# Self-attention: the normalising product on GpSimd, V's bias after it, V copied by ScalarE, the transpose back two slots later

**Trace summary.** How to read it: one execution, slowest core, us unless ns; L and a number is a source line. 1 busy time by engine, 2 the same in 40 slices (tenths; PEclk the granted TensorE clock), 3 DMA queues, 4 the chain that set the end, 5 groups by cost and what they waited for, 6 DMA issues and landing times. The chain is left out here.

```text
span 3227.9 us, 40008 instructions
## 1 busy us (share of the span) xinstructions
PE 2812.8 (87%) x15460; PEld 1676.6 (52%) x15460; DVE 1735.4 (54%) x2867; ACT 1024.8 (32%) x1328; POOL 500.1 (15%) x606
## 2 busy tenths in 40 slices
PE   7999976775798899699989999599999699996999
PEld 3444434443222322266668887355555577774655
DVE  5777766775888888433111111477776354542232
ACT  2444432332455555312112222144444122121110
POOL 2232222222111210000400000210100111210000
PEclk9999998988899999899989999799999799998999
DMA  6252411001011111210145553543422100000000
GB/s 97 34 67 34 50 25 46 23 23 38 32 34 49 49 36 34 75 59 14 52 136 182 183 191 127 78 52 46 55 33 23 56 2 1 2 0 30 19 13 20
DMA packets 152287, 171.11 MB, mean 53 GB/s; under 512 B 25020, under 2 KB 138812, under 8 KB 152124
## 3 DMA queue, kind: packets, MB, share of 16 engines
q1 hardware_dynamic: 147160, 154.56, 21.0%
q0 software_dynamic: 4992, 14.69, 1.5%
HBM read 88.70 MB, written 25.17 MB: 35 GB/s over the span
## 5 line engine op out<-in xcount | busy, mean ns | idle before, releaser
L884 DVE TENSOR_REDUCE a1Mx<-ps 128x2 f32<-128x1024 f32 x256 | 306.2, 1215 | 32.2 <-PE ps L718 29.0
L803 ACT ACTIVATE a1Pt<-ps 128x1024 f32<-128x1024 f32 x256 | 257.3, 1022 | 200.8 <-PE ps L696 200.2
L884 DVE TENSOR_REDUCE a2Mx<-ps 128x4 f32<-128x512 f32 (+2 forms) x192 | 196.7, 1041 | 52.1 <-PE ps L678 51.9
L884 DVE TENSOR_REDUCE a0Mx<-ps 128x4 f32<-128x512 f32 (+2 forms) x192 | 196.7, 1041 | 47.4 <-PE ps L678 46.0
L803 ACT ACTIVATE a0Pt<-ps 128x1024 f32<-128x1024 f32 (+1 forms) x192 | 164.0, 880 | 161.6 <-PE ps L701 160.0
L803 ACT ACTIVATE a2Pt<-ps 128x1024 f32<-128x1024 f32 (+1 forms) x192 | 164.1, 880 | 160.8 <-PE ps L678 160.8
L2038 PE MATMUL ps<-e_w,e_hT 128*128 128x256 f32 x768 | 172.2, 382 | 12.3 <-ACT e_hT L2065 12.3
L2065 ACT ACTIVATE e_hT<-ps,e_b 128x256 f32<-128x256 f32 x192 | 80.6, 471 | 301.4 <-PE ps L2029 301.4
L2029 PE MATMUL ps<-e_xsT,e_w 128*128 128x256 f32 x768 | 172.2, 383 | 2.5 <-DMA e_w<-L_ffn_W 2.5
L678 PE MATMUL ps<-mask_q,identb 128*128 128x128 bf16 (+2 forms) x704 | 174.2, 248 | 0.0
L2038 PEld LDWEIGHTS ps<-e_w,e_hT 128*128 128x128 f32 x768 | 143.9, 190 | 36.7 <-ACT e_hT L2065 18.1
(11 more groups left out here) (283 smaller groups left out, 5211.5 us busy)
## 6 DMA issues: line engine op xcount, KB each, us to landing
e_w<-L_ffn_W SPq DMA_DIRECT2D x48, 1024.0 KB, 7.5
a0Q<-a0parts SPq DMA_DIRECT2D x64, 128.0 KB, 4.1
a0K<-a0parts SPq DMA_DIRECT2D x64, 128.0 KB, 5.6
a1Q<-a1parts SPq DMA_DIRECT2D x128, 64.0 KB, 2.6
a1K<-a1parts SPq DMA_DIRECT2D x128, 64.0 KB, 2.6
a2Q<-a2parts SPq DMA_DIRECT2D x64, 128.0 KB, 3.9
a2K<-a2parts SPq DMA_DIRECT2D x64, 128.0 KB, 5.7
sorted_rows<-x0zeros SPq DMA_DIRECT2D x8, 768.0 KB, 3.6
```

The costliest lines, as they stand in the source:

```text
L803: nc.scalar.activation(to[:, hs[0]:hs[-1] + 1, 0:w], unit_view(bank, len(hs), w), ACT.Exp, scale=1.0 / math.sqrt(HD)).then_inc(A["exp_done ...
L884: nc.vector.reduce_max(cols, unit_view(bank, len(hs), w), AX.X).then_inc(A["max_done"], 1)
```

**Starting point.**

- median of 3 runs: 3234.2 us (3234.06 to 3242.08)
- profiled execution, its own time: 3229.53 us
- span of the trace: 3227.9 us
- TensorE busy: 2812.8 us (87%)
- VectorE busy: 1735.4 us (54%)
- ScalarE busy: 1024.8 us (32%)
- GpSimd busy: 500.1 us (15%)
- VectorE, row maxima of a1 / a2 / a0: 306.2 / 196.7 / 196.7 us
- ScalarE, exponentials of a1 / a2 / a0: 257.3 / 164.1 / 164.0 us

**Computes.**

```python
qkv = x @ qkv_w + qkv_b                    # a2 has no bias
logits = einsum('bqhd,bkhd->bhqk', q, k) * scale    # a0, a2: causal mask; a2: also a linear bias
att = softmax(logits, axis=-1)
out = einsum('bhqk,bkhd->bqhd', att, v).reshape(b, s, d)
return out @ out_w + out_b
```

**Change tried.** VectorE's `norm` now ends with the reciprocals. GpSimd multiplies and, where there is a bias, adds V's bias to the normalised rows. A new step `final`, at the fourth slot of groups 0 and 2, is the transpose back on VectorE. `joined` is held twice. ScalarE copies V out of PSUM with no bias. The V side steps stand four slots earlier, and the output side steps at slots (1, 1) and (1, 2) where they were at (0, 3) and (1, 1).

```diff
-                joined = sb(st, tag + "joined", [P, S])
+                joined = [sb(st, f"{tag}joined{i}", [P, S]) for i in range(2)]
...
                         if b + 1 < B:
-                            sides[1, 2] = ("v", b + 1, 0)
-                            sides[1, 3] = ("v", b + 1, 1)
+                            sides[0, 2] = ("v", b + 1, 0)
+                            sides[0, 3] = ("v", b + 1, 1)
                         if b:
-                            sides[0, 3] = ("out", b - 1, 0)
-                            sides[1, 1] = ("out", b - 1, 1)
+                            sides[1, 1] = ("out", b - 1, 0)
+                            sides[1, 2] = ("out", b - 1, 1)
...
                                 if kt == 1 and late >= 0:
                                     step("norm", late // 16, late // 4 % 4)
+                                if kt == 3 and g in (0, 2) and (b or g):
+                                    step("final", b - (g == 0), int(g == 0))
...
                     step("norm", B - 1, 3)
+                    step("final", B - 1, 1)
...
+                            elif kind == "norm":
+                                b, g = arg
+                                tt, rr, to = turned[:, g % 2, :], recip[:, g % 2, :], joined[g // 2]
+                                blocks = tt.rearrange("p (n c) -> p n c", c=32)
+                                half = to[:].rearrange("p (n c) -> p n c", c=32)[:, :, HD * (g % 2):HD * (g % 2) + HD]
+                                if g % 2 == 0 and b:
+                                    pool.wait_ge(A["ot_done"], 2 * b + g // 2 - 1)
+                                pool.wait_ge(A["recip_ready"], n)
+                                last = nc.gpsimd.tensor_tensor(
+                                    out=half, in0=blocks[:, :, 0:HD],
+                                    in1=rr.rearrange("p (n o) -> p n o", o=1).broadcast_to([P, S // 32, HD]), op=ALU.mult)
+                                if v_bias_d is not None:
+                                    if n == 1:
+                                        pool.wait_ge(A["bias_loaded"], 1)
+                                    link(last)
+                                    last = nc.gpsimd.tensor_tensor(
+                                        out=half, in0=half,
+                                        in1=v_bias[:, g, :].rearrange("p (o c) -> p o c", o=1).broadcast_to([P, S // 32, HD]),
+                                        op=ALU.add)
+                                last.then_inc(A["joined_ready"], 1)
...
+                            elif kind == "v":
+                                b, i = arg
+                                if n == 1:
+                                    act.wait_ge(A["ones_ready"], 1)
+                                act.wait_ge(A["v_ready"], n)
+                                nc.scalar.activation(V[b % 2][:, 2 * i:2 * i + 2, :, 0:HD],
+                                                     ps[:, bank, :].rearrange("p (t h d) -> p t h d", t=2, h=H), ACT.Copy)\
+                                    .then_inc(A["v_done"], 1)
...
-                                whole = joined[:].rearrange("p (n c) -> p n c", c=32)
+                                if n > 2:
+                                    dve.wait_ge(A["joined_ready"], n - 2)
                                 dve.wait_ge(A["pv_ready"], n)
                                 nc.vector.transpose(tt, pv).then_inc(A["pv_free"], 1)
                                 dve.wait_ge(A["pv_free"], n)
-                                link(nc.vector.reciprocal(rr, blocks[:, :, HD]))
-                                last = nc.vector.tensor_tensor(
-                                    whole[:, :, HD * (g % 2):HD * (g % 2) + HD], blocks[:, :, 0:HD],
-                                    rr.rearrange("p (n o) -> p n o", o=1).broadcast_to([P, S // 32, HD]), ALU.mult)
-                                if g % 2:
-                                    link(last)
-                                    nc.vector.transpose(OT[:, g // 2, :], joined[:]).then_inc(A["ot_done"], 1)
+                                nc.vector.reciprocal(rr, blocks[:, :, HD]).then_inc(A["recip_ready"], 1)
+                            elif kind == "final":
+                                b, i = arg
+                                dve.wait_ge(A["joined_ready"], 2 * n)
+                                nc.vector.transpose(OT[:, i, :], joined[i][:]).then_inc(A["ot_done"], 1)
...
-                            elif kind == "v":
-                                b, i = arg
-                                if n == 1:
-                                    dve.wait_ge(A["ones_ready"], 1)
-                                dve.wait_ge(A["v_ready"], n)
-                                nc.vector.tensor_tensor(
-                                    out=V[b % 2][:, 2 * i:2 * i + 2, :, 0:HD],
-                                    in0=ps[:, bank, :].rearrange("p (t h d) -> p t h d", t=2, h=H),
-                                    in1=v_bias[:].rearrange("p (o h d) -> p o h d", o=1, h=H).broadcast_to([P, 2, H, HD]),
-                                    op=ALU.add).then_inc(A["v_done"], 1)
```

More of the change, by code:

```diff
@@ L127 @@
 qk_ready hi_ready split_done v_ready v_done tm_ready tm_done max_in0 max_in1 fixed_in0 fixed_in1 wo_in stack_in0 stack_in1 x_in y_in0 y_in1
-ones_ready bias_loaded kept_out stats_ready rstd_ready apply_done bias_in add_done out_ready x_done dve_link pool_link""".split()
+ones_ready recip_ready joined_ready bias_loaded kept_out stats_ready rstd_ready apply_done bias_in add_done out_ready x_done dve_link pool_link""".split()
 def bass_decoder(nc, a, out):
@@ L305, in attention @@
                 qk_bias = sb(st, tag + "qk_bias", [P, 4])
-                v_bias = sb(st, tag + "v_bias", [P, D])
+                v_bias = sb(st, tag + "v_bias", [P, 4, HD])
                 o_bias = sb(st, tag + "o_bias", [P, D])
@@ L494, in _ @@
                             n += load(sp, qk_bias[:], qk_bias_d)
-                            n += load(sp, v_bias[:], broadcast_rows(v_bias_d, D))
+                            for j in range(4):
+                                n += load(sp, v_bias[32 * j:32 * j + 32, :, :],
+                                          v_bias_d.rearrange("(g j c) -> j g c", g=4, j=4)[j:j + 1].broadcast_to([32, 4, HD]))
                         if o_bias_d is not None:
@@ L579, in _ @@
                         if qk_bias_d is None:
-                            nc.gpsimd.memset(qk_bias[:], 0.0)
-                            last = nc.gpsimd.memset(v_bias[:], 0.0)
-                            link(last)
+                            link(nc.gpsimd.memset(qk_bias[:], 0.0))
                         pool.sem_inc(s["const_ready"], 1)
```

**Predicted.** TensorE and VectorE were taken to bound the self-attentions in turns, VectorE mostly around a normalisation. The terms summed as 3 + 25 + 7 - 5 - 8 = 22 us gained, giving 3212 us, with 3190 to 3232 us holding it 8 times in 10.

**After the run.** New time over old: 0.9884, so faster.

The kernel after takes 3200.41 us (3194.95 to 3204.1), the kernel before in the same runs 3236.71 us (3234.06 to 3242.08). The ratio is 0.9884, with a 95% interval of 0.9861 to 0.9908: about 36 us less by the medians, where 22 us were forecast. The spans of the two traces are 3227.9 and 3193.3 us.

What follows compares the result with a forecast made beforehand.

Steps and rivals of the forecast that it cites:

- VectorE is the limit around a normalisation: In the self-attentions, the turn back takes 0.71 us in the normalisation's slot; TensorE then idles 1.41 us until maxima free banks.
- The multiplies are worth 25 us: Three self-attentions: 50.5 us of multiplies leave VectorE; half counted, 25 us, since most precede a maximum TensorE waits for.
- the later transpose 7: Moving the 48 turns back out of the crowded slot to two slots later: 0.15 us net each, 7 us gained.
- V's eviction 3: V's eviction, 33 us over three attentions, leaves VectorE; it stands behind TensorE's own product, so 3 us gained in all.
- 5 us for the ends: GpSimd's detour, hidden by two slots except at each attention's end, costs 1 to 2 us there, 5 us in all.
- ScalarE's copies, and output products that now share a slot with a normalisation, give back 8 us: ScalarE's 48 V copies and output products now in a normalisation's slot were expected to lose perhaps 8 us of the gain.
- The detour by GpSimd costs 5 us at the ends of the attentions: GpSimd's multiply, about 0.65 us, doubled by the bias add, is hidden except at attention ends: 5 us lost in all.
- GpSimd's and ScalarE's queues as a danger: Strongest way to a slower kernel, 3246 us: GpSimd's queue and ScalarE's V copies delay products; over 0.3% slower, chance 0.08.

**Why the forecast got the direction and missed the cause.**

**The main cause.** The change gets rid of an idle time of TensorE, and it does so in two ways at once: it puts a side product into it (a product of V or of the output, which TensorE does beside a slot's own work), and it makes VectorE, which TensorE waits for, lighter. The new place alone brings most of the gain, with no work taken from VectorE. An attention (a0, a1 or a2) has 16 slots a batch, numbered 0 to 15. The kernel before lost time in slot 2 of each batch: VectorE was busy with a normalisation and the layer norm's statistics, TensorE had no side product there, and it stood idle for 1.62 us in a0 until VectorE had read the maxima. In slot 7 stood a product of V, some 1.9 us, where TensorE was the limit: without it the slot of a0 fell from 4.10 to 2.31 us. With the side products at their new places alone, and all work left on its engine, the kernel took 3204.07 us where the kernel before took 3235.58 us: 31.5 of about 36 us. With one product of V moved alone, from slot 7 to slot 2, it took 3206.96 us against 3231.17 us. With the side products at their new places and the transpose back two slots later, but the multiply and V's copy still on VectorE, it took 3196.36 us, as fast as the whole change (3200.41 us) within the spread. The lighter VectorE is a second way to much of the same gain: with all of the change but slot 2 left without a side product, the kernel took 3203.83 us against 3231.17 us.

The forecast, 22 us, came near the 36 us in part by luck. Its gains were those of a lighter VectorE, and the multiply or V's copy put back on VectorE changes nothing that the times show. What alone brings 31.5 us stood in its sum as a cost.

**"VectorE is the limit around a normalisation."** Right. The idle time is there, and it is VectorE's multiply, transpose and statistics that make it. The wait that the forecast took from the trace of a1, 1.41 us in slot 2, is even one that the moved side products leave as it is, since V's product comes behind it. The same product of Q and K in the second batch of a1, with the side products moved alone and in the kernel after:

```profile
889.52 0.39 PE L692 MATMUL ps<-a1Q,a1K 64*128 64x512 f16 x2 [1.41 <-DVE a1Mx L884]
```

```profile
894.40 0.39 PE L716 MATMUL ps<-a1Q,a1K 64*128 64x512 f16 x2 [0.17 <-DVE a1Mx L916]
```

So in a1 the lighter slot does shorten TensorE's wait, by 1.24 us. With the later transpose alone, on top of the moved side products, it was 0.69 us.

**"The multiplies are worth 25 us, the later transpose 7, V's eviction 3."** Near in sum, but only for a kernel that the change did not make. With the engine moves and the later transpose in, but slot 2 left without a side product, the kernel took 3203.83 us against 3231.17 us, a gain of 27 us; the sum of these terms less 5 us for the ends is 30 us. No run splits that gain among the three. In the kernel that was made, V's product filled the idle time of slot 2 in a0 and a2 and a part of it in a1, and there, with the whole change in, the multiply put back on VectorE gave 3197.71 us and V's copy put back 3199.51 us, against 3200.41 us for the whole change. Nothing was left for them to win that the times can show. The later transpose, with nothing else moved from the side products' new places, took the time from 3204.07 to 3196.36 us; that fits the 7 us, but the intervals overlap. The two remedies do not add up: 24 to 31 us for placing alone, 27 us for engine work and the later transpose alone, about 36 us for both.

**"ScalarE's copies, and output products that now share a slot with a normalisation, give back 8 us."** This is the step that failed. The new order of the side products was booked as a cost, and it alone gave 31.5 us where this term took 8 us off. Nor did ScalarE's copies cost anything that the times show, as the 3199.51 us with V copied by VectorE say. The forecast looked at which slot the output products went to, and did not ask which slot had none: the four slots with a side product of output or V were 3, 5, 6 and 7 and became 2, 3, 5 and 6. In a2, where the placing was followed by no other effect, a batch fell from 55.2 to 53.9 us, by slot 7 (-1.79) and slot 2 (+0.54), and the kernel after has just the same 53.9 us.

**"The detour by GpSimd costs 5 us at the ends of the attentions."** Right in kind and half in size. From the last product with V to the last transpose back the three attentions took 2.70, 3.34 and 2.68 us with the side products moved alone and 3.83, 4.46 and 2.99 us in the kernel after, 2.6 us more.

**The clock was a part of it.** In the kernel before, the granted clock of TensorE fell to half in five short stretches inside the steady part of a0 and a1, 20.4 us in all, and each began in slot 2 or within 0.05 us of its end, behind idle time of TensorE in that slot (1.62 us in a0; 1.41 and 1.03 us in a1). One of them, by stretches of the kernel before (columns: stretch, length, busy us and instructions of PE, PEld, DVE, ACT, POOL, granted clock, DMA share, GB/s):

```profile
220.00:284.00 64.00, 58.15 (x404) 29.65 (x402) 48.06 (x77) 27.56 (x35) 19.24 (x30) 0.95 0.38 52
284.00:287.40 3.40, 3.40 (x16) 1.48 (x15) 2.01 (x3) 0.00 (x0) 2.43 (x5) 0.51 1.15 123
287.40:340.00 52.60, 48.41 (x351) 25.30 (x353) 39.85 (x62) 23.80 (x30) 13.83 (x20) 1.00 0.33 44
```

A product with V in this stretch takes 1.51 us for its eight parts, where the same one takes 0.85 us in the timeline with V's product moved. That is why a0's slot 3 has a median of 5.71 us before and 4.10 us with the places moved. The three batches of a0 with such a stretch took 55.7, 57.4 and 55.7 us, the other steady ones 54.1 us: 1.6 + 3.3 + 1.6 = 6.5 us. In a1 two batches took 67.2 us where the others took 65.7 us, 3 us more. The trace with the side products moved alone has no such stretch in a steady batch of any attention. From its first to its last product with V the three attentions took 15.5, 5.8 and 7.1 us less there, 28.4 us of the 29.8 us between the two traces. So some 9 of these are the clock's, as far as one profile of each shows, and some 19 us the product hidden. The other executions point the same way: the kernel before took 3220.94 us in the one with the highest mean granted clock, 0.952, and the kernel with the side products moved 3199.24 us at the same 0.952, 22 us less, where the medians are 31.5 us apart. The page "TensorE: Matmul & The Clock Gate" of the Trainium skill, section "What's actually happening", says that the chip grants half the clock by default and that TensorE's activity releases it. The trace agrees in so far as each fall follows idle time. Idle time alone does not tell when the clock falls, since two of the five steady batches of a0 with the same 1.62 us kept it. Nor does a filled slot 2 keep such stretches away for good: in the kernel after with V copied by VectorE, TensorE waited 1.52 us in slot 7 of a0's third batch and from 1.8 us after that wait ran at half the clock for some 10 us, and the batch took 57.3 us where the next took 51.7 us. No run here held the idle time and the clock apart.

**VectorE and GpSimd got in each other's way, and it was not decisive.** In a0 VectorE's multiply took 1.83 us instead of 0.42 when it met GpSimd's bias add, which happened in 6 of its 32 multiplies. The timeline of the kernel before shows it, with TensorE's wait at the end of slot 5 for VectorE's next instruction, the addition of the output's product to X:

```profile
293.45 2.35 POOL L642 TENSOR_TENSOR X<-X,a0o_bias 128x1024 f32<-128x1024 f32 x1
...
294.26 1.83 DVE L894 TENSOR_TENSOR a0joined<-a0turned,a0recip 128x256 f32<-128x256 f32 x1
...
296.74 1.06 PE L741 MATMUL ps<-a0Pt,a0V 128*32 128x512 f32 x8 [1.29 <-DVE X L936]
```

The multiply ends at 296.09 us, 0.29 us after GpSimd's add (293.45 + 2.35 = 295.80). The Trainium skill's page "GPSIMD Engine Reference", section "Key points", says that GpSimd shares its SBUF interfaces with VectorE and contends with VectorE instructions that have two SBUF inputs. The trace agrees: the multiply has two, and VectorE's transposes out of PSUM, which met the same adds, took 0.71 us as elsewhere. On GpSimd the multiply took 0.62 us each time in a0, and slot 5 of a0 fell from 4.76 to 3.40 us; with the multiply put back on VectorE it took 4.76 us again. It was not decisive, since with the side products moved alone slot 5 kept its 4.76 us and the kernel still took 3204.07 us.

**Where a part of that gain went.** It turned into a wait for the row maxima of a coming group. In the kernel after, slot 7 takes 2.95 us in a0 and 3.59 in a1, where it took 2.31 and 3.14 us with the side steps moved alone. The timeline of a1 after the change (SPq is the queue of DMA issues):

```profile
971.64 6.47 SPq L538 DMA_DIRECT2D a1K<-a1parts  x8
...
978.15 2.77 SPq L559 DMA_DIRECT2D a1max_rows<-a1mx  x4
...
982.00 0.39 PE L716 MATMUL ps<-a1Q,a1K 64*128 64x512 f16 x2 [1.82 <-DMA a1max_rows<-a1mx]
```

The four transfers of the maxima are issued at 978.15 us, behind eight transfers of K whose issue took 6.47 us on the same queue, and TensorE idles 1.82 us for them. In slot 7 of the five steady batches of a1 this wait was between 0.64 and 1.82 us. In the kernel before TensorE had V's product to do in this slot. With V copied by VectorE slot 5 of a1 takes 4.97 us in place of 4.53 us and slot 7 takes 3.14 us in place of 3.59 us: what one gains, the other loses.

**GpSimd's and ScalarE's queues as a danger.** They were not one. The transposes back waited 3.1 us in all for GpSimd in a1, and with V copied by VectorE the time was 3199.51 us, so ScalarE's copies cost nothing that the times show.

**What stays open.** From the side products' new places alone (3204.07 us) to the whole change (3200.41 us) the intervals overlap. The slots show more: 2.2 us a batch in a1 (65.3 to 63.1) and 0.7 in a0. In one profile of each, the three attentions take 10.4 us less from the first to the last product with V, 8.9 us of it in a1. Of these, 2.6 us go into the detour at the ends and 3.5 us into a longer time from the first row maximum to the first product with V, in a0, and the traces are 4.8 us apart. Whether that longer time belongs to the change or varies from execution to execution is not settled, and so neither is how much of the slots' gain stays in the long run.

**What to carry to other kernels.**

When a schedule has fixed slots, measure the length of each slot from the starts of one instruction that occurs once in each, and write beside it what the busiest engines do there. A slot where TensorE waits for another engine is a cheap place for TensorE work from a slot where TensorE is the limit. Here the slot that took it in grew by 0.01 us in a0, 0.54 us in a2 and 0.82 us in a1, and the other fell by 1.79, 1.79 and 1.29 us. Such a move needs no new semaphore and loads no other engine. Count a stall once: if a change both lightens the engine that makes it and fills it with work, the gains do not add.

**What the runs showed of the hardware that was not expected.**

In the kernel before, an idle time of some 1.6 us in a0 and of 1.41 and 1.03 us in a1, met once a batch, was followed in some batches by 3.4 or 6.8 us at half the clock (1.2 GHz), and these cost as much again as the idle time itself: slot 3 of a0 took 5.71 us in place of 4.10 where a stretch of 3.4 us fell on it. VectorE's multiply, 0.42 us when alone, took 1.83 us beside an add of GpSimd of 2.35 us, so that it ended only 0.29 us after the add. GpSimd took 0.62 us for the multiply of 128x256 elements and 0.73 us for the add of V's bias on the same elements.
